# Attention and mixture-of-experts block on one core: the per-tile work after attention placed inside the attention loop

## The diff under test

In attention's loop, tile n now also carries the work of the tiles before it. For tile n - 1 the sums are gathered by DMA from the output tile in SBUF, inverted by VectorE, written to DRAM and loaded back broadcast, and GpSimd multiplies the output by them. For tile n - 2 TensorE projects and transposes, VectorE adds the residual and takes the statistics. For every second tile the routing of a pair of tiles runs, an operation or two beside each pair of score banks, and GpSimd scatters the rows. ScalarE, no longer VectorE, copies the attention output from PSUM, and it also copies the transposed tokens. Three tiles' worth of steps follow the last attention tile. TensorE adds the bias for five pairs of 28 where it was six. The queries of a tile are loaded one tile ahead into two buffers, where a whole image had been held. The expert weights are loaded and split in the rounds of the first stage, one expert a round, stored to DRAM, and the parts of the second matrix loaded again after attention; the first matrix's parts are loaded from DRAM for each block, where they had come from SBUF. The attention loops are fully unrolled.

```diff
-        PE_PAIRS = (3, 8, 12, 17, 22, 26)
+        PE_PAIRS = (3, 9, 14, 19, 25)
...
+            def store_weights(e):
+                sp.wait_ge(w_split, 4 * e + 4)
+                sp.dma_start(w1_dram[bass.ds(e, 1)].rearrange("e p n -> (e p) n"), w1s[:].rearrange("p w h -> p (w h)").bitcast(F32)).then_inc(w_out, 16)
+                sp.dma_start(w2_dram[bass.ds(e, 1)].rearrange("e p n -> (e p) n"), w2s[:].rearrange("p j w c -> p (j w c)").bitcast(F32)).then_inc(w_out, 16)
...
+            for n in range(NT + 2):
+                if n + 1 < NT:
...
+                m = n - 1
+                if 0 <= m < NT:
+                    need(sp, x2_done, m - 1)
+                    sp.dma_start(xr[:, m % V], x[:, m * QT:(m + 1) * QT]).then_inc(xr_in[m % V], 16)
+                    sp.wait_ge(o_done, NG * (m + 1))
+                    need(sp, r_out, 16 * (m - 1))
                     for g in range(NG):
...
+                        for j in range(GRP):
+                            row, to = j * VW + HD, (GRP * g + j) * (QT // 32)
+                            sp.dma_start(sums[to:to + QT // 32, m % V], ob[row:row + 1, m % V, g].rearrange("p (i c) -> p i c", c=32)).then_inc(sum_in, 16)
+                if m - 1 >= 0:
+                    sp.wait_ge(x2_done, m)
+                    sp.dma_start(x2_dram[:, (m - 1) * QT:m * QT], x2[:, (m - 1) % V]).then_inc(x2_out[(m - 1) % V], 16)
+                if 0 <= m < NT:
+                    sp.wait_ge(r_done, m + 1)
+                    sp.dma_start(r_dram[:, m * QT:(m + 1) * QT].rearrange("h (i c) -> h i c", c=32), sums[:, m % V]).then_inc(r_out, 16)
+                    sp.wait_ge(r_out, 16 * (m + 1))
+                    need(sp, on_done, NG * m)
+                    for g in range(NG):
+                        src = r_dram[g * GRP:(g + 1) * GRP, m * QT:(m + 1) * QT].unsqueeze(1).broadcast_to([GRP, VW, QT])
+                        sp.dma_start(bc[:, g], src).then_inc(bc_in, 16)
+
+            sp.wait_ge(pv_done, CPT * NT)
+            sp.wait_ge(w_out, 32 * E)
...
-            with pool.Fori(0, NT) as n:
+            def scale(m):
+
+                pool.wait_ge(bc_in, 16 * NG * (m + 1))
                 for g in range(NG):
-                    pool.wait_ge(o_done, NG * n + g + 1)
-                    pool.dma_start(o_dram[g, :, bass.ds(n * QT, QT)], ob[:, g, :]).then_inc(o_out[g], 16)
+                    nc.gpsimd.tensor_tensor(ob[:, m % V, g], ob[:, m % V, g], bc[:, g], ALU.mult).then_inc(on_done, 1)
...
+            for n in range(NT + 3):
+                if 1 <= n <= NT:
+                    scale(n - 1)
+                if routed(n) is not None:
+                    scatter_rows(routed(n))
...
+            def take_o(n, g):
+
+                act.wait_ge(pv_done, CPT * n + NC * (g + 1))
+                need(act, proj_done, n - 1)
+                nc.scalar.activation(ob[:, n % V, g], ps[:, 4, 0:QT], ACT.Copy).then_inc(o_done, 1)
...
+            def copy_tokens(m):
+
+                act.wait_ge(tr_done, m + 1)
+                need(act, row_done, VS * (m // V))
+                nc.scalar.activation(xt2[:, m % V].rearrange("p a c -> p (a c)"), ps[0:TT, 5, 0:SUB * C], ACT.Copy).then_inc(copied, 1)
+
+            def normalise(i, u, a):
+
+                need(act, row_out, 16 * TOPK * VS * i)
+                c = u * SUB + a
+                nc.scalar.activation(rw[:, u, a, :, 0:C], xt2[:, u, a].unsqueeze(1).broadcast_to([TT, TOPK, C]), ACT.Identity,
+                                     bias=small[:, 6, c:c + 1], scale=small[:, 5, c:c + 1]).then_inc(row_done, 1)
...
+            def beside(n, p):
+
+                if p == 2 and 1 <= n <= NT:
+                    take_o(n - 1, 1)
+                if p == 15 and n < NT:
+                    take_o(n, 0)
+                if p == 20 and 2 <= n < NT + 2:
+                    copy_tokens(n - 2)
...
+            def split_weights(e):
...
+                need(dve, w_out, 32 * e)
+                nc.vector.tensor_scalar(w1s[:, 0], of(w1_sb).rearrange("p e h -> p (e h)"), fln[:, 0, bass.ds(e, 1)], None, ALU.mult).then_inc(w_split, 1)
+                nc.vector.tensor_copy(w2s[:, :, 0], of(w2_sb).rearrange("p e j c -> p (e j) c")).then_inc(w_split, 1)
+                dve.wait_ge(w_split, 4 * e + 2)
+                nc.vector.scalar_tensor_tensor(w1s[:, 1], of(w1_sb).rearrange("p e h -> p (e h)"), fln[:, 0, bass.ds(e, 1)],
+                                               w1s[:, 0].bitcast(F32), ALU.mult, ALU.subtract).then_inc(w_split, 1)
+                nc.vector.tensor_tensor(w2s[:, :, 1], of(w2_sb).rearrange("p e j c -> p (e j) c"), w2s[:, :, 0].bitcast(F32), ALU.subtract).then_inc(w_split, 1)
...
+            def beside(n, p):
+
+                m = n - 1
+                if p == 8 and 0 <= m < NT:
+                    dve.wait_ge(sum_in, 16 * NG * GRP * (m + 1))
+                    nc.vector.reciprocal(sums[:, m % V], sums[:, m % V]).then_inc(r_done, 1)
+                m = n - 2
+                if 0 <= m < NT:
+                    u = m % V
+                    if p == 5:
+                        dve.wait_ge(proj_done, m + 1)
+                        dve.wait_ge(xr_in[u], 16 * (m // V + 1))
+                        need(dve, x2_out[u], 16 * (m // V))
+                        nc.vector.scalar_tensor_tensor(x2[:, u], ps[:, 5, 0:QT], vecs[:, 3:4], xr[:, u], ALU.add, ALU.add).then_inc(x2_done, 1)
+                    if p == 22:
+                        dve.wait_ge(copied, m + 1)
+                        for a in range(SUB):
+                            mm = nc.vector.bn_stats(stats[:, u * SUB + a], xt2[:, u, a])
+                        step(mm)
+                    if p == 24:
+                        steps.wait()
+                        for a in range(SUB):
+                            mm = nc.vector.bn_aggr(mv[:, u * SUB + a], stats[:, u * SUB + a])
+                        mm.then_inc(mv_done, 1)
...
+                if p == 13:
+                    steps.wait()
+                    nc.vector.tensor_tensor(oh_b[:], OH1, OH2, ALU.add).then_inc(oh_done, 1)
+                    nc.vector.tensor_tensor(GAP_T, M2, M1, ALU.subtract).then_inc(gap_done, 1)
+                if p == 17:
+                    dve.wait_ge(pos_done, i + 1)
+                    step(nc.vector.tensor_tensor(POS, ps[0:TT, 5, 0:VS * E].rearrange("p (a e) -> p a e", e=E), per_expert(tail[0:TT]), ALU.add))
+                    steps.wait()
+                    nc.vector.tensor_tensor(tail[:], ps[:, 5, VS * E:VS * E + E], tail[:], ALU.add).then_inc(pos_read, 1)
...
+            for n in range(NT + 3):
                 for p in range(PPT):
...
+                    if n < NT and p not in ON_PE:
+                        add_bias(n, n % NQ, p)
+                    beside(n, p)
...
+            def project(m):
+
+                pe.wait_ge(on_done, NG * (m + 1))
+                need(pe, copied, m)
+                if m % 2 == 0:
+                    need(pe, lg_done, m // 2)
+                for g in range(NG):
+                    mm = nc.tensor.matmul(ps[:, 5, 0:QT], pw_sb[:, g], ob[:, m % V, g], start=(g == 0), stop=(g == NG - 1))
+                mm.then_inc(proj_done, 1)
+
+            def turn_tokens(m):
+
+                pe.wait_ge(x2_done, m + 1)
+                if m % 2 == 0:
+                    need(pe, pos_read, m // 2)
+                for a in range(SUB):
+                    mm = nc.tensor.transpose(ps[0:TT, 5, a * C:(a + 1) * C], x2[:, m % V, a * TT:(a + 1) * TT], ident[:])
+                mm.then_inc(tr_done, 1)
+
...
+            for n in range(NT + 3):
+                if n < NT:
+                    if n % NQ == 0:
+                        b = n // NQ
+                        pe.wait_ge(kv_in[b % 2], 16 * (2 * PARTS + 1) * (b // 2 + 1))
+                    pe.wait_ge(q_in[n % 2], 32 * (PARTS + 1) * (n // 2 + 1))
+                for q in range(CPT):
+                    if n < NT:
+                        scores(n, q)
+                    if q < LAG and 1 <= n <= NT:
+                        values(n - 1, CPT + q - LAG)
+                    if q >= LAG and n < NT:
+                        values(n, q - LAG)
+                    if q == 1 and 2 <= n < NT + 2:
+                        project(n - 2)
+                    if q == 8 and routed(n) is not None:
+                        places(routed(n))
+                    if q == 10 and 2 <= n < NT + 2:
+                        turn_tokens(n - 2)
+                    if q == 12 and n % 2 == 1 and n >= 3:
+                        logits((n - 3) // 2)
+
```

More of the change, by code:

```diff
@@ L98, in metaformer_kernel @@
     shift = dram("shift", (H, TOK), F32)
-    o_dram = dram("o_dram", (NG, C, TOK), F32)
     r_dram = dram("r_dram", (H, TOK), F32)
@@ L148, in metaformer_kernel @@
         b2t = sb(ctx, "b2t", [C, E], F32)
[L151 to L170, removed]
+        weights = ExitStack()
+        w1_sb = sb(weights, "w1_sb", [C, E, HID], F32)
+        w2_sb = sb(weights, "w2_sb", [128, E, HC, C], F32)
         early = ExitStack()
```

(152 more changed lines are left out.)

414 lines of the change are left out of this document (138 added, 276 removed).

## The program it belongs to

```python
x = x + _L0_conv_ref(_ln_c(x), ...)   # x: (4, 128, 56, 56); attention, 8 heads of 16,
                                      # 3136 queries and 784 keys an image
    attn = jnp.einsum('bhnd,bhmd->bhnm', q, k) * scale
    bias = pos_emb[REL[..., 0], REL[..., 1]][:, :Nk]
    attn = jax.nn.softmax(attn + bias, axis=-1)
    out = jnp.einsum('bhnm,bhmd->bhnd', attn, v)
    out = out.transpose(0, 2, 1, 3).reshape(B, N, C) @ proj_w + proj_b
t = _to_tokens(x)                     # 12544 tokens of 128
t = t + _L0_ffn_ref(_ln_t(t), ...)    # 8 experts of 512 hidden
    logits = xt @ Wr + br             # two experts a token, gates from the softmax
    top_p, top_idx = jax.lax.top_k(jax.nn.softmax(logits, axis=-1), 2)
    xe = xn[None] * ln_g[:, None] + ln_b[:, None]   # xn: xt normalised a second time
    h = gelu(einsum('end,edh->enh', xe, W1) + b1);  y = einsum('enh,ehd->end', h, W2) + b2
```

## Baseline

| what | value |
|---|---|
| median of 3 runs | 1999.55 us (1998.72 to 2002.42) |
| the profiled execution: its time, and its span | 1993.19 us, 1991.5 us |
| busy: PE, DVE, ACT, POOL | 76%, 65%, 58%, 30% |
| scores L1300, bias on PE L1305 and L1306, values L1316 (PE busy) | 313.8, 140.0, 124.0, 380.6 us |
| bias added by DVE, L953 | 616 of 1085 ns |
| exponential on ACT, L761 | 616 of 950 ns, 168 of 905 ns |
| first exponential starts | 237.40 us |
| attention output copied from PSUM by DVE, L939 | 56 of 613 ns |

### One profiled run, no edit

How to read it: one execution, slowest core, us unless ns; L and a number is a source line. 1 busy time by engine, 2 the same in 40 slices (tenths; PEclk the granted TensorE clock), 3 DMA queues, 4 the chain that set the end, 5 groups by cost and what they waited for, 6 DMA issues and landing times. The chain is left out here.

```text
span 1991.5 us, 34084 instructions
## 1 busy us (share of the span) xinstructions
PE 1516.2 (76%) x8916; PEld 871.4 (44%) x8916; DVE 1291.8 (65%) x2087; ACT 1155.8 (58%) x1660; POOL 592.4 (30%) x607
## 2 busy tenths in 40 slices
PE   5885299999999899999999444555545999999923
PEld 3453133333333233333333123333334999999912
DVE  2335277777777677777777425454453888888757
ACT  3544188888878688888888401211122887887700
POOL 4232100000000000000000006666664677777710
PEclk8888599999999799999999755555655999999955
DMA  8433662114111411111000345555535555555489
GB/s 223 156 124 135 111 119 50 29 43 88 29 43 29 84 29 43 33 43 29 15 14 15 115 128 151 157 158 150 153 108 129 180 192 191 186 188 191 146 236 291
DMA packets 155064, 225.67 MB, mean 113 GB/s; under 512 B 30904, under 2 KB 130712, under 8 KB 154840
## 3 DMA queue, kind: packets, MB, share of 16 engines
q1 hardware_dynamic: 128680, 166.48, 30.2%
q0 software_dynamic: 18240, 45.24, 7.5%
q10 hardware_dynamic: 8064, 12.85, 2.0%
HBM read 110.19 MB, written 77.74 MB: 94 GB/s over the span
## 5 line engine op out<-in xcount | busy, mean ns | idle before, releaser
L953 DVE TENSOR_TENSOR sbias<-ps,bias 112x896 f32<-112x896 f32 x616 | 645.4, 1085 | 244.9 <-PE ps L1300 200.7
L761 ACT ACTIVATE prob<-sbias 112x896 f32<-112x896 f32 x616 | 575.5, 950 | 203.5 <-DVE sbias L953 183.2
L1300 PE MATMUL ps<-qst,kst 49*112 49x448 f32 x1568 | 313.8, 438 | 106.3 <-ACT prob L761 50.0
L1316 PE MATMUL ps<-prob,vst 112*32 112x448 f32 x3136 | 380.6, 558 | 3.6 <-DVE ob L939 2.4
L1300 PEld LDWEIGHTS ps<-qst,kst 49*112 49x112 f32 x1568 | 125.9, 173 | 463.6 <-DVE sbias L953 200.1
L677 POOL DMA_INDIRECT y_dram<-yv,xb x219 | 272.9, 1246 | 102.6 <-issue 76.6
L648 POOL DMA_DIRECT2D o_dram<-ob x56 | 30.3, 541 | 883.7 <-DVE ob L939 883.7
L666 POOL DMA_INDIRECT rows<-rw,idx x224 | 220.3, 983 | 154.8 <-issue 119.0
L1345 PE MATMUL ps<-on,pw_sb 128*128 128x448 f32 x112 | 92.7, 982 | 156.9 <-DVE on L1001 156.9
L1399 PE MATMUL ps<-x_r,w1c 128*128 128x384 f32 x584 | 168.4, 349 | 0.0
L1409 PE MATMUL ps<-h_r,w2c 128*128 128x384 f32 x584 | 167.5, 347 | 0.5 <-ACT yc L818 0.5
(11 more groups left out here) (186 smaller groups left out, 1853.1 us busy)
## 6 DMA issues: line engine op xcount, KB each, us to landing
w1c<-w1p SPq DMA_DIRECT2D x73, 512.0 KB
qst<-q_parts SPq DMA_DIRECT2D x168, 112.0 KB
xb<-rows SPq DMA_DIRECT2D x73, 193.5 KB, 2.6
q_parts<-qp SPq DMA_DIRECT2D x56, 224.0 KB, 2.0
o_dram<-ob POOLq DMA_DIRECT2D x56, 224.0 KB, 2.2
on<-o_dram SPq DMA_DIRECT2D x28, 448.0 KB
bc<-r_dram SPq DMA_DIRECT2D x56, 224.0 KB
yt<-y_dram SPq DMA_DIRECT2D x28, 448.0 KB, 7.9
```

What stands on the lines that cost most here:

```text
L761: nc.scalar.activation(prob[:, q % PSLOTS, 2 * hp:2 * hp + 2, :], src, ACT.Exp).then_inc(exp_done, 1)
L953: nc.vector.tensor_tensor(sbias[:, slot], ps[0:KC, BANKS[slot]:BANKS[slot] + 2, 0:QT], bias_rows(qt, r).unsqueeze(1).broadcast_to([KC, 2, ...
L1300: mm = nc.tensor.matmul(ps[0:KC, BANKS[slot] + e, 0:QT], kst[b][rows_e, pair, r * KC:(r + 1) * KC], qst[rows_e, qt, pair, :], start=True, ...
L1316: mm = nc.tensor.matmul(ps[j * VW:(j + 1) * VW, 4 + g, 0:QT], vst[b][:, r, GRP * g + j, :], prob[:, q % PSLOTS, j, :], start=(r == 0), sto ...
```

## Expected

Attention was taken as bound by TensorE, with routing following alone. From a span of 1991.5 us, first stage +25, attention +65 and 407 us shrinking to 62 gave 1737, plus about 8 outside the profile: 1746 us, range 1695 to 1815.

## On the chip

The kernel now needs 6.6% less time.

The kernel takes 1868.42 us (median of 4 runs, 1862.18 to 1874.10) where it took 2000.99 us beside it: a ratio of 0.9336, with a 95% interval of 0.9302 to 0.9370. It is faster by 6.6%, about half of what was forecast (1746 us).

What follows compares the result with a forecast made beforehand.

Steps and rivals of the forecast that it cites:

- The direction: Whole kernel: faster with chance 0.95, within 0.2% with 0.01, slower with 0.04.
- the largest term: Between attention's end and the blocks: 407 us shrink to about 62, as routing leaves the path.
- the first stage: Stage before attention: grows by about 25 us, as 4 MB of weights come in and 8 MB go out.
- The blocks and the end: Expert blocks and the kernel's end: stay as they are.
- The mechanism named: First stage: VectorE stands in the rounds until the weights land, part of the growth of about 25 us.
- the tile of 33.8 us: Attention's loop: three engines near 30 us wait in order for each other; 2.3 us more a tile, 65 us in all.
- a shared loop could stall: Attention's loop: take-outs, DMA round trips and routing steps block in-order queues; 44 us a tile, 2030 us; chance of slower 0.04.
- bias of five pairs on TensorE, not six: Attention's loop: TensorE loses one bias pair in six, about 1.6 us a tile; VectorE gains 1.1 us.

## Review

### Why the prediction was wrong

The direction and the largest term were right. The kernel became faster, 1868.42 us for 2000.99, because the routing stage left the path: the 411 us between attention's end and the first block became 74.5, where the forecast had 407 becoming 62. Attention, 164 us longer, and the first stage, 40.5 us longer, took over half of that back. The blocks and the end kept their time (461.3 and 462.0 us), as forecast.

The first stage was forecast to grow by 25 us and grew by 40.5. The mechanism named, VectorE standing in the rounds until the weights land, is there: in the changed kernel that one wait is 24.2 us. No run separates the other 16 us; VectorE's splitting of the weights, busy for 18.7 us in these rounds, is the likely part, since the wait ahead of the first scores hardly changed (33.5 and 34.6 us).

The step that failed is the tile of 33.8 us, the time forecast for each of attention's 28 tiles, which had taken 31.5. It added up the work of each engine at TensorE's high clock (30.5 us for TensorE, 29.7 for ScalarE, 28.8 for VectorE, whose own terms add up to 28.4), and put 3.3 us of waiting on the fullest. The low clock was no term of it. Measured are 37.4 us. The work had not been put too low: by the busy time from 400 to 1200 us, ScalarE has 28.1 us a tile and VectorE 27.3. TensorE was busy 715.24 of these 800 us, 33.4 us a tile, at a mean granted clock of 0.88. With 23.2% of the time at the low level, 8.7 us of a tile are low. Matmuls there took 1.65 to 1.8 times as long (four scores 1.09 us for 0.66, eight values 1.72 for 0.96), so about 3.6 us of the tile are what the low level costs, and about 29.8 us were TensorE's work at the high clock (estimates from these numbers). The missing 3.6 us a tile are then 3.6 us of low clock and 0.7 us more waiting, less 0.7 us of work that wasn't there. Over 28 tiles that is the 99 us that attention took beyond its forecast. That a shared loop could stall had been named, at a tile of 44 us and with little chance; what came lies between, and its main part is the clock.

The main cause of the measured outcome, on the losing side, is thus that the work put into attention's loop brings TensorE's clock down to its lower level for 23.2% of attention, where it was 2.5%: mostly because the three coupled engines wait for each other although none is full over a tile, and in places behind TensorE's own short products. Shown for the waits: the kernel before, with operations of the same kinds put into VectorE's and ScalarE's attention queues and nothing added to TensorE, slowed by 107 us (2005.04 to 2112.24). Both engines had room by their busy time, yet the granted clock fell from 0.98 to 0.89, each time behind a wait of TensorE of 1.0 us or more. Scores pass through three pairs of PSUM banks from TensorE to VectorE to ScalarE and back. In one place ScalarE was full for 11 us with such steps of 0.6 us between its exponentials, TensorE waited 1.93 us for a score bank, and 21 us at 0.51 followed. A busy share over the whole tile doesn't show that, since eight of these steps stand in one run of eight pairs.

TensorE's operations alone, put into the kernel before, cost 96 us, work and clock together. There TensorE waited less than before, and still the clock fell to 0.93 in the mean, 12 times of 13 at or shortly behind eight logits products with four transposes ahead, and no wait over 0.34 us. All inserts together cost 241 us, more than the two apart (203). No chain from insert to insert, no DMA for them and no unrolled code was needed. In the changed kernel 24 of 32 falls stand in or behind waits of 1 us or more, and 8 shortly behind the logits.

The Trainium skill's page "TensorE: Matmul & The Clock Gate", section "A second HAM failure mode: psum-queue depth-cycling", tells of a kernel whose matmul groups cycle through PSUM banks with short pauses, and whose clock swings between its two levels and costs throughput. This case's trace agrees where VectorE and ScalarE alone had more to do: 21 us at 0.51 between stretches at 1.00, behind a wait of 1.93 us for a score bank.

Single stalls explain little of it. With the inversion of the sums moved so late that VectorE's 42.8 us of waiting fell to 4.4, the kernel took 1845.78 us, about 23 less, and 20.7% of attention was still at the low clock. Without seven eighths of the logits as well it took 1831.41, and 22% was low: where the falls behind the logits went, falls behind waits stood in their place.

The part "bias of five pairs on TensorE, not six" was forecast at 1.6 us a tile. It is worth more in this company: with six pairs put back the changed kernel's ratio to the kernel before was 0.9688, not 0.9336, which is 70 us more, or 2.5 us a tile.

What stays open: how much a tile would take if the clock stayed high with the same waits, since no run sets the clock; how the 96 us of TensorE's operations divide between their work and the clock; and whether the inserts can be placed so that the clock stays high, which wasn't tried beyond two moves.

### What to carry to other kernels

A busy share is room only if the work comes in pieces that the buffers between the engines can hide: with three pairs of score banks, steps of 0.6 to 1.7 us on any of the three engines were felt by the others. When work goes into a loop that TensorE bounds, price TensorE at both clock levels, and look at the granted clock of the loop after, since a busy TensorE at 0.88 hides its loss as busy time. Short products on TensorE itself deserve the same look, since here the clock fell behind them without a wait. Dummy inserts in the kernel before, one engine at a time, can tell about what a merge will cost before its dependencies are written: here a tile of 40.1 us, where the merged kernel with the same six bias pairs on TensorE came to about 39.9.

### What the runs showed of the hardware

The clock did not come back soon though TensorE showed no pause: after a wait of 1.93 us it was 0.51 for 21 us in which TensorE was busy 21.00 us, and then 1.00. In the changed kernel the longest low stretch that began in attention lasted 27.3 us.

Nor did it fall only behind waits: with TensorE's operations alone added to the kernel before, it was 1.00 for 9 us in which TensorE was busy 8.67 us, ending with eight logits products (16 instructions in 1.79 us), and then 0.52 for 7 us.

Eight gathers of 1.8 KB each held SyncE's queue for 6.34 us, and the last landed 1.94 us later by the chain of waits. The Trainium skill, "SBUF — State Buffer", section "The DMA setup-cost knee", says that each transfer pays a fixed time of roughly 2 us whatever its size; the 1.94 us agree. Here the issuing of eight in a row took over three times as long.
